# Expert program of TensorE written out tile by tile, gate rows of the gather table written by ScalarE's queue

## The diff under test

TensorE's part of the expert stage is no longer a loop: all 71 tiles and the three steps behind them are written out, and before each step one entry of `tile_expert` is loaded (3 ahead of the first). The other engines keep their loop. The gate rows are first spread over all partitions in on-chip memory (`gb_bc`, loaded by GpSimd's queue), and ScalarE's queue writes them from there to the table: two batches before its last splits of `wg`, two after it has scaled `a_cn`. The load of the padding rows moves to before the last loads of `wg`. `hd_hi` and `hd_lo` move so that they, not the buffers used earlier, share memory with `gb_bc`, and ScalarE waits for the gate rows before it first writes them.

```diff
@@ -176,6 +176,8 @@
         cols = r2.take("cols", [P, BATCH, 6])
         stat = r2.take("stat", [P, 8, BATCH, HC])
         rv_row = r2.take("rv_row", [1, BATCH, D])
+        r2.rewind(r2.at + 64)
+        gb_bc = r2.take("gb_bc", [P, BATCH, D])
         r2.rewind(per_pass)
         stage_d = r2.take("stage_d", [P, 2, D_CHUNK])
         sb_bc = r2.take("sb_bc", [P, BATCH, D])
@@ -183,12 +185,12 @@
         xt = r2.take("xt", [P, HC, P])
         x2buf = r2.take("x2buf", [P, 2, D])
         h2 = r2.take("h2", [P, 2, D])
-        hd_hi = r2.take("hd_hi", [P, 2, HC, P], F32R)
-        hd_lo = r2.take("hd_lo", [P, 2, HC, P], F32R)
         bn2 = r2.take("bn2", [P, 2, 6])
         mv2 = r2.take("mv2", [P, 2, 2])
         std2 = r2.take("std2", [P, 2])
         rstd2 = r2.take("rstd2", [P, 2])
+        hd_hi = r2.take("hd_hi", [P, 2, HC, P], F32R)
+        hd_lo = r2.take("hd_lo", [P, 2, HC, P], F32R)
 
         r2.rewind(regional)
         top = r2.take("top", [P, TILES, 8])
@@ -268,6 +270,7 @@
         wghi_done = sem("wghi_done")
         wglo_done = sem("wglo_done")
         gram_done = sem("gram_done")
+        gb_in = sem("gb_in")
         gb_out = sem("gb_out")
         pad_out = sem("pad_out")
 
@@ -342,6 +345,8 @@
         e_y = sem("e_y")
         e_ys = sem("e_ys")
 
+        gate_v = h2_dram[:, D:2 * D].rearrange("(b p k) d -> p b k d", b=BATCH, p=P)
+
         def gram_copies(b):
             g = ps[:, 2 * b:2 * b + 2, :]
             return ((g12[:, b, :], g[:, 0, P:D]), (xs_raw[:, b, 0:1], g[:, 0, D:D + 1]),
@@ -394,19 +399,13 @@
         PEEL = ETILES % UNROLL
         assert PEEL > OUT_LAG
 
-        def expert_steps(eng, step, lag, enter=lambda s, n: None):
-
-
-
-            enter(0, PEEL)
+        def expert_steps(eng, step, lag):
             for s in range(PEEL):
                 step(s, s % ROWBUFS, lambda n, s=s: s >= n, lambda n, bufs, s=s: (s - n) // bufs)
             with eng.Fori(0, (ETILES - PEEL) // UNROLL) as m:
-                enter(m * UNROLL + PEEL, UNROLL)
                 for j in range(UNROLL):
                     step(m * UNROLL + (PEEL + j), (PEEL + j) % ROWBUFS, lambda n: True,
                          lambda n, bufs, j=j: m * (UNROLL // bufs) + (PEEL + j - n) // bufs)
-            enter(ETILES, lag)
             for s in range(ETILES, ETILES + lag):
                 step(s, s % ROWBUFS, lambda n, s=s: s - n < ETILES, lambda n, bufs, s=s: (s - n) // bufs)
 
@@ -441,6 +440,7 @@
                 11: load(outb_bc, out_b.partition_broadcast(P), attw_in), 13: lambda: modulation_weights(1)})
 
 
+            sp.dma_start(out[TOKENS:TOKENS + P, :], x[0, 0:P, :]).then_inc(pad_out, 16)
             for n in range(G_FIRST, G_CHUNKS):
                 sp.wait_ge(wglo_done, n - GBUFS + 1)
                 sp.dma_start(stage_g[:, n % GBUFS, :], wg[:, n * G_CHUNK:(n + 1) * G_CHUNK])\
@@ -448,11 +448,6 @@
 
 
             sp.wait_ge(mod_out, 16)
-            for b in range(BATCH):
-                sp.dma_start(h2_dram[b * SEQ:(b + 1) * SEQ, D:2 * D], mod_dram[b, 3:4, :].to_broadcast([SEQ, D]))\
-                  .then_inc(gb_out, 16)
-            sp.dma_start(out[TOKENS:TOKENS + P, :], x[0, 0:P, :]).then_inc(pad_out, 16)
-
 
             sp.wait_ge(xhat_done, TILES)
             sp.wait_ge(wglo_done, G_CHUNKS)
@@ -538,12 +533,18 @@
             for b in range(BATCH):
                 for n in range(G_FIRST + G_LATER * b, G_FIRST + G_LATER * (b + 1)):
                     split_high(n, n % GBUFS, n // GBUFS + 1)
+            def gate_rows(b):
+                act.dma_start(gate_v[:, b, :, :], gb_bc[:, b:b + 1, :].to_broadcast([P, TB, D])).then_inc(gb_out, 16)
+
             act.wait_ge(mod_out, 16)
             act.wait_ge(bkv_in, 16 * BATCH)
             for b in range(BATCH):
                 act.wait_ge(att_pe["acn"], b + 1)
                 act.activation(a_cn[:, b, :, :], bank[b][:, :].rearrange("p (i d) -> p i d", i=HC), ACT.Copy)\
                    .then_inc(att_ev["acn"], 1)
+            act.wait_ge(gb_in, 16)
+            for b in range(2):
+                gate_rows(b)
             for n in range(G_FIRST + G_LATER * BATCH, G_CHUNKS):
                 split_high(n, n % GBUFS, n // GBUFS + 1)
             for b in range(BATCH):
@@ -557,12 +558,16 @@
                 for j in range(HC):
                     ins = act.activation(a_cn[:, b, j, :], a_cn[:, b, j, :], ACT.Copy, scale=stat[:, 6, b, j:j + 1])
                 ins.then_inc(att_ev["scaled"], 1)
+            for b in range(2, BATCH):
+                gate_rows(b)
 
             def second_pass(b, k, have):
                 t = b * TB + k
                 i, o = k % 2, 1 - k % 2
                 if have(5):
                     act.wait_ge(d_th, t - 4)
+                    if not have(6):
+                        act.wait_ge(gb_out, 16 * BATCH)
                     if have(7):
                         act.wait_ge(d_gate, t - 6)
                     act.activation(hd_hi[:, o, :, :], bank[2][:, 0:D].rearrange("p (i q) -> p i q", i=HC), ACT.Copy)\
@@ -872,9 +877,9 @@
             experts = []
 
             def load_experts(s, n):
-                experts[:] = nc.values_load_multi_w_load_instructions(
-                    tile_expert[0:1, bass.ds(s, E_LAG + n)], engines=[mybir.EngineType.PE], min_val=0,
-                    max_val=EXPERTS - 1, skip_runtime_bounds_check_because="counts of thresholds among EXPERTS - 1")[1]
+                experts.extend(nc.values_load_multi_w_load_instructions(
+                    tile_expert[0:1, s:s + n], engines=[mybir.EngineType.PE], min_val=0,
+                    max_val=EXPERTS - 1, skip_runtime_bounds_check_because="counts of thresholds among EXPERTS - 1")[1])
 
             def expert_step(s, k, have, taken):
 
@@ -928,7 +933,11 @@
                 elif have(1):
                     gate_product()
 
-            expert_steps(pe, expert_step, E_LAG, load_experts)
+
+            load_experts(0, E_LAG)
+            for s in range(ETILES + E_LAG):
+                load_experts(s + E_LAG, 1)
+                expert_step(s, s % ROWBUFS, lambda n, s=s: n <= s < ETILES + n, lambda n, bufs, s=s: (s - n) // bufs)
 
 
         @block.vector
@@ -1337,6 +1346,7 @@
             pool.dma_start(mod_dram.rearrange("b r d -> b (r d)"), mod_sb[:]).then_inc(mod_out, 16)
             pool.wait_ge(mod_out, 16)
             pool.dma_start(ga_bc[:], mod_dram[:, 0, :].partition_broadcast(P)).then_inc(ga_in, 16)
+            pool.dma_start(gb_bc[:], mod_dram[:, 3, :].partition_broadcast(P)).then_inc(gb_in, 16)
 
 
             for b in range(BATCH):
```

## What the kernel has to compute

```python
mod = silu(c) @ wmod                      # six rows of 256 for each batch: sa, ca, ga, sb, cb, gb
ga, gb = sign(ga) * max(|ga|, 0.25), sign(gb) * max(|gb|, 0.25)
h = layernorm(x) * (1 + ca) + sa
x = x + ga * attention(h)
h = layernorm(x) * (1 + cb) + sb
gate_hidden = h @ W_A[e].T                # for each expert e, rank 64
scores = sqrt(sum(gate_hidden ** 2)); top 2 of 8, softmax over the two
y[e] = (silu(gate_hidden @ W_B[e].T) * (h @ W_up[e].T)) @ W_down[e].T
x = x + gb * sum over the two experts of weight * y[e]
```

## The kernel as it stood

| what | before |
|---|---|
| time, median of 3 (lowest to highest) | 647.95 us (645.12 to 649.94) |
| the profiled execution: its time, its span | 645.45 us, 643.7 us |
| TensorE busy, share of the span | 534.5 us, 83% |
| 90 to 143 us: TensorE busy, granted clock, DMA share | 25.43 us, 0.70, 0.64 |
| 143 to 239 us: TensorE busy, granted clock, DMA share | 91.95 us, 0.94, 0.54 |
| 380 to 420 us: TensorE busy, granted clock, DMA share | 37.37 us, 0.96, 0.43 |
| the four writes of gate rows, 1 MB each, issue to landing | 18.7 to 40.9 us |

### Its profile

One profiled execution on the slowest core, in us unless ns is written; L12 is line 12 of the kernel. 1 busy time (PEld: TensorE's weight loads), 2 busy tenths in 40 slices (PEclk: granted clock), 3 DMA queues, 4 the chain that ended last, 5 costly groups with the idle time before them and its releaser, 6 DMA issues.

```text
span 643.7 us, 13162 instructions
## 1 busy us (share of the span) xinstructions
PE 534.5 (83%) x3391; PEld 472.2 (73%) x3392; DVE 392.7 (61%) x1096; ACT 298.4 (46%) x746; POOL 295.5 (46%) x306
## 2 busy tenths in 40 slices
PE   3978997308999994576989898998989899898993
PEld 2855696305777762555989798997979899898982
DVE  4575663306999998992646465565646556464652
ACT  5575132015777762453544344454534445353541
POOL 1025412005777771452556464564546555464632
PEclk9699996756999997697989899999989999898998
DMA  8771527655655540002335344343434444343531
GB/s 263 233 219 36 141 69 92 108 134 162 187 177 180 177 134 17 2 0 82 74 77 99 74 91 81 73 95 76 96 68 92 87 79 93 73 91 72 89 59 25
DMA packets 50870, 65.55 MB, mean 102 GB/s; under 512 B 6204, under 2 KB 45120, under 8 KB 50824
## 3 DMA queue, kind: packets, MB, share of 16 engines
q0 software_dynamic: 16384, 29.01, 23.2%
q1 hardware_dynamic: 33784, 35.68, 20.2%
q10 hardware_dynamic: 672, 0.53, 0.3%
HBM read 47.46 MB, written 22.04 MB: 108 GB/s over the span
## 4 chain that ended last, share of the span: by engine, by line
DMA 35%; PE 22%; issue 19%; DVE 8%; SPq 7%; POOL 4%; ACT 2%; POOLq 2%; DVEq 0%; ACTq 0%
DMA out<-y,dest 29%; POOL out L1434 4%; PE ps L821 4%; PE ps L802 3%; SPq L452 3%; DMA xbuf<-in_x 3%; PE ps L804 2%; PE ps L654 2%; PE ps L803 2%; SPq L454 2%; DVE in_col L1220 2%; DVE in_row L1220 1%; PE ps L691 1%; PE ps L719 1%; DMA stage_g<-in_wg 1%
## 5 line engine op out<-in xcount | busy, mean ns | idle before, releaser
L1434 POOL DMA_INDIRECT out<-y,dest x71 | 112.8, 1588 | 49.9 <-issue 16.7
L1421 POOL DMA_INDIRECT rows<-h_rows,token x71 | 70.3, 990 | 120.5 <-ACT gate L634 115.8
L802 PE MATMUL ps<-wg_hi,h_hi 128*128 x284 | 90.8, 320 | 1.0 <-DVE h_lo L1264 1.0
L802 PE MATMUL ps<-wd_hi,act_hi 128*128 x284 | 88.3, 311 | 3.0 <-DVE act_lo L1280 1.5
L804 PE MATMUL ps<-wg_hi,h_lo 128*128 x284 | 84.8, 299 | 0.0
L803 PE MATMUL ps<-wg_lo,h_hi 128*128 x284 | 84.8, 299 | 0.0
L804 PE MATMUL ps<-wd_hi,act_lo 128*128 x284 | 82.1, 289 | 0.0
L803 PE MATMUL ps<-wd_lo,act_hi 128*128 x284 | 82.0, 289 | 0.0
L621 ACT ACTIVATE silu<-ps 128x512 f32<-128x512 f32 x71 | 42.5, 599 | 63.3 <-PE ps L892 63.3
L640 ACT ACTIVATE gt<-ps 128x128 fp32r<-128x128 f32 x71 | 19.7, 278 | 92.5 <-PE ps L654 92.5
L802 PEld LDWEIGHTS ps<-wd_hi,act_hi 128*128 128x128 f32 x284 | 55.9, 197 | 4.6 <-issue 4.1
(11 more groups left out here) (224 smaller groups left out, 1303.8 us busy)
## 6 DMA issues: line engine op xcount, KB each, us to landing
stage_g<-in_wg SPq DMA_DIRECT2D x32, 208.0 KB, 3.0
xbuf<-in_x SPq DMA_DIRECT2D x48, 128.0 KB, 2.5
h_rows<-mod_rows SPq DMA_DIRECT2D x4, 1024.0 KB, 33.3
stage_d<-in_wd SPq DMA_DIRECT2D x32, 128.0 KB, 2.1
out<-x2buf SPq DMA_DIRECT2D x32, 128.0 KB, 1.9
h_rows<-h SPq DMA_DIRECT2D x32, 128.0 KB, 1.9
x_more<-in_x SPq DMA_DIRECT2D x16, 128.0 KB, 3.6
rows<-h_rows,token POOLq DMA_INDIRECT x71, 3.4
```

The lines of the kernel that those rows point to most:

```text
L802: pe.matmul(out_, hi, w_hi, start=first, stop=False)
L1421: pool.indirect_dma_start(rows[:, s % ROWBUFS, :], None, h2_dram, bass.IndirectOffsetOnAxis(ap=token[:, s:s + 1], axis=0))\
L1434: pool.indirect_dma_start(out, bass.IndirectOffsetOnAxis(ap=dest[:, s:s + 1], axis=0), y[:, s % YBUFS, :], None, compute_op=ALU.add).then_ ...
```

## A guess before measuring

The prediction took TensorE to set the pace in the expert stage, and the second pass to wait for its first tile of x. It summed 648 - 24 - 14 = 610 us, with a range of 600 to 632 us.

## Measured

Change in run time: -8.9%.

The changed kernel takes 586.7 us (median of 10 runs, 584.67 to 591.29) against 645.09 us before (median of 10 runs, 638.65 to 649.94): a ratio of 0.9115, 95% interval 0.9076 to 0.9155. It is 58 us faster, well beyond the 38 us that were forecast.

The account below looks back on a forecast made before the run.

Parts of the forecast that it names:

- 24 us from the expert stage: TensorE's loop turns: 24 of 31 us counted as gained, from 20.7 us of waits and some 10 us of slower matmuls.
- 14 us from the middle: Between attention's end and the second pass: 24 us open with the gate rows on another queue, 14 of them taken.
- That discount: Expert stage: one 0.3 us read at each tile, mostly hidden by TensorE's queue, so 24 of 31 us counted.
- Its estimate for the read: At TensorE's loop turn: eleven entries at GpSimd's 0.30 us each would take about 3 us.
- The prediction's 10 us for this: Expert stage: matmuls run slower after a stop, up to 1.6 us more each, some 10 us over all turns.
- two of the charges: Middle: 4 MB of writes delay the last weight splits and hold ScalarE; `cb_bc` stands behind them; 14 of 24 us taken.
- The other side: Register reads drain TensorE's queue 71 times, taking back 21 us, and the second pass starts no earlier: about 650 us.
- the two discounts: Expert stage counted at 24 of 31 us, the middle at 14 of 24 us.

## Looking back

### Why the prediction was wrong

It said 610 us, within 600 to 632 us, by 24 us from the expert stage and 14 us from the middle. The measured time is 586.7 us. Both terms pointed the right way and both were too small, by about 8 us and about 12 us; 3 of the 23 us come from the starting point, 648 us from 3 runs where 10 runs gave 645.09 us.

**The main cause** of the 58 us is two waits of TensorE that the change removes, each shown by a run of its own: the stops for the reads at the turns of its loop (20.7 us), and the late start of the second pass behind gate rows that came slowly from DRAM (24.9 us). With TensorE's program written out alone the kernel took 613.57 us (32.6 us less than before); with the gate rows alone 621.46 us (24.7 us less).

**The expert stage: mechanism right, term too small.** The prediction traced the stops of TensorE to the read of eleven entries at a turn of the loop, worked out 31 us for the stops and the slower matmuls behind them, and then counted only 24, in case the reads of one entry at each tile were not all hidden. That discount failed: the reads were hidden, TensorE is busy 40.00 us of 40 after the change, and the stage became 31.8 us shorter. That the read is the cause was shown with all tiles written out but the entries read eleven at a time: stops of about 2 us came back, 16.2 us in all against 21.0 us with the loop, and with 618.29 us nearly the whole cost. The other 4.8 us of the stops are the turn of the loop, which the prediction did not count apart. Its estimate for the read, eleven times GpSimd's 0.30 us, came near the 2.82 us measured, in part by luck: ten entries read while TensorE was idle took 1.28 us.

The stage before and then after (the window, its length and TensorE's busy time; the granted clock is the third number from the right):

```profile
292.73:635.18 342.45, 314.98 (x2342) 304.51 (x2343) 190.22 (x425) 153.89 (x356) 178.48 (x139) 0.96 0.42 80
267.37:578.00 310.63, 305.47 (x2342) 297.57 (x2343) 189.26 (x425) 153.03 (x356) 177.87 (x139) 0.98 0.46 89
```

Of the 31.8 us, 22.3 us are idle time of TensorE, 20.7 us of it the eight stops; 9.5 us are busy time, for the same number of matmuls. Busy time by stretch behind two of the stops, and 1 us within the first stretch, before:

```profile
401.43:410.43 9.00, 9.00 (x61) 8.84 (x62) 3.93 (x10) 3.70 (x9) 4.06 (x4) 0.82 0.24 46
439.59:448.59 9.00, 9.00 (x69) 8.72 (x70) 4.61 (x11) 4.21 (x10) 5.16 (x4) 1.00 0.32 71
402.40:403.40 1.00, 1.00 (x6) 1.00 (x6) 0.42 (x1) 0.53 (x2) 0.20 (x1) 0.50 0.00 0
```

After a stop of 2.63 us the matmuls run for some time at the lower level of 1.2 GHz (0.50), a mean of 0.82 over 9 us; after another, of 2.71 us, they run at 2.4 GHz at once. Over the 9 us behind each of the eight stops the clock was 0.81 to 0.85 six times and 1.00 twice, which costs 9.7 us by estimate. The prediction's 10 us for this were right in sum, though not every stop costs them. The 9.5 us of busy time are not these alone: in the first 15 us of the stage the clock was 0.80 before and 0.63 after.

**The middle: mechanism wrong, term too small.** The prediction saw that the second pass waited for x behind the gate rows and found 24 us open, but it took the queue for the reason ("with the gate rows on another queue"). So it charged the new place with what the old one had suffered and counted 14: 4 MB still to move, the last splits of the weights delayed, ScalarE held while it issues, `cb_bc` late. That is the step that failed. Hardly any of it came: an issue held ScalarE for 0.54 to 0.69 us, the writes landed in 6.1 us and `cb_bc` in 5.4 us. The last loads of `wg` did land later, in 5.7 to 6.6 us where it had been 2.4 to 3.3 us, but the second pass began when attention ended (which itself ended 2 us earlier), 25.6 us sooner than before. What had been slow was the source. Each write read one row of 1 KB in DRAM 1024 times, and while these reads ran other loads were slow too, whichever queue issued them:

| | from one row in DRAM | from on-chip memory |
|---|---|---|
| SyncE's queue, ahead of the loads of x | 613.57 us | 589.11 us |
| ScalarE's queue, two writes before the last splits of `wg` and two after | 618.35 us | 586.7 us |

All four have the expert program written out. Changing the queue and the place alone gains nothing; changing the source alone gains all. With the slow source on ScalarE's queue two of the charges did come: a load of `wg` waited 22.13 us, and `cb_bc` took 17.9 us. With the row read 1024 times replaced by 1024 different rows in DRAM, on ScalarE's queue, the kernel took 591.53 us.

The Trainium skill says in "Trainium Kernel Development and Optimization", section Key Constraints, that DMAs of all queues run on the same 16 DMA engines, so that another queue saves only issue time. The runs agree: with the slow source on ScalarE's queue, a load on SyncE's queue waited 22.13 us in place of 6.58 us.

**The other side** that the prediction named, a read that drains TensorE's queue 71 times and a second pass that starts no earlier (650 us), did not occur. Without the two discounts its own numbers give 648 - 31 - 24 = 593 us, which is below the range that it stated.

### What to carry to other kernels

Where a stop is explained by an operation that the change breaks up or takes away, a discount needs a row of its own: what would still wait, and for how long. A queue that issues slowly can be the victim of what its transfers read; before work is moved to another queue, compare the landing time of the suspect with that of a transfer of like size (33.3 us for 1 MB here, where another of 1 MB landed in 7.1 us). Read values into an engine's registers a few at a time, close to where they are used: eleven at once stopped TensorE for about 2 us or more, and one at a time stopped it for nothing that shows.

### What the runs showed of the hardware

- A load of 11 entries from on-chip memory into TensorE's registers took 2.65 to 2.95 us within the expert stage, one of a single entry 0.30 us. That is not a fixed price for an entry: 10 entries took 1.28 us and 3 took 0.48 us ahead of the first tile, while TensorE was idle. What makes the loads within the stage longer is open. The single one disappears behind the matmuls in flight: no gap is seen at 4.23 us a tile. The Trainium skill, "DMA: Bandwidth & Descriptors", section Latency and other measured facts, gives a floor of about 600 ns for a `tensor_load`; the 0.30 us measured here, from on-chip memory, decide.
- A stop of TensorE of about 2 us can be followed by a lower clock, and a longer stop need not be. With stops of 1.80 to 2.24 us the clock was 0.81 over the 9 us behind each of the eight; with stops of 2.20 to 2.73 us it was 0.81 to 0.85 behind six and 1.00 behind two.
- One row of 1 KB read 1024 times from DRAM is slow: 24.1 us to landing for 1 MB, against 7.5 us for 1024 different rows in DRAM and 6.1 us from on-chip memory, all with the same 4,832 packets on the same queue. Meanwhile a load of other rows on another queue waited 22.13 us, against 9.26 us and 6.58 us.
